# Attention stage of a four-layer kernel: one negated maximum over two banks, layer-normalised rows made by GpSimd, routing statistics and places in other positions, squares of the context in the expert tile loop

### What does this kernel compute?

```python
def _L0_xattn_ref(src, tgt, src_mask, tgt_mask, W_src, b_src, W_tgt, b_tgt, W_out, b_out):
    # B=32 batches, S=128 tokens, 8 heads of 16, source width 256, target width 128
    src_trans = (jnp.einsum('bsf,of->bso', src, W_src) + b_src) * src_mask[:, :, None]
    tgt_trans = (jnp.einsum('btf,of->bto', tgt, W_tgt) + b_tgt) * tgt_mask[:, :, None]
    src_key, src_val = jnp.split(src_trans, 2, axis=2)
    ...
    scores = jnp.einsum('bthd,bshd->bhts', q, k) / np.sqrt(HEAD_DIM)
    scores = jnp.where(src_mask[:, None, None, :] == 0, -jnp.inf, scores)
    attn = jax.nn.softmax(scores, axis=-1)
    tgt_update = jnp.einsum('bhts,bshd->bthd', attn, v).reshape(b, t, OUT_SIZE)
    return jnp.einsum('btf,of->bto', jnp.concatenate([tgt, tgt_update], axis=2), W_out) + b_out

x = x + _L0_xattn_ref(ctx_2048, _layernorm(x), mask, mask, ...)
x = x + _L0_ffn_ref(_layernorm(x), ...)      # 8 experts, each token goes to its best 2, softmax of the two gates
x = x + _L1_xattn_ref(_layernorm(x), ctx_2048, ...)   # has rmsnorm(ctx): squares of the context summed per token
x = x + _L1_ffn_ref(_layernorm(x), ...)      # 8 experts, each takes its best 32 tokens of each batch
```

### What was edited?

The eight PSUM banks become two tensors of four, so that one reduction reads both banks of a batch and writes the negated maximum; the factor 1/4 of the scores goes into the keys (scale of the key copy, and the key bias scaled once). GpSimd makes the normalised rows of groups 2 to 7 by two instructions each of 512 elements a partition; VectorE keeps groups 0 and 1. The routing statistics of a group (moments, mean, variance) move from the end of its own loop body to the next body, after the fourth batch's maximum, which itself moves ahead of keys and place arithmetic. The place matmuls move behind the third batch's multiplication; the slots are therefore given later in the body. ScalarE's exponentials of the fourth batch are split around a copy. The squares of the context move from attention into the tile loop, one in every second tile, and what depends on them (reciprocal root, the weighting of the patches by GpSimd) moves behind that loop.

```diff
+        lower = stack.enter_context(nc.psum_tensor("lower", [128, 4, 4, 128], F32))
+        upper = stack.enter_context(nc.psum_tensor("upper", [128, 4, 4, 128], F32))
+        pb = [(lower, upper)[n // 4][:, n % 4, :, :] for n in range(8)]
@@ TensorE
             def attention(g, following, q, p):
-                turn_probs(g, 0); scores(g, 2); attend(g, 0); turn_probs(g, 1)
-                if p is not None:
-                    pe.wait_ge(Z["v_sb"], g + 1)
-                    places(p)
-                scores(g, 3)
-                if p is not None:
-                    pe.wait_ge(Z["place_done"], p + 1)
+                turn_probs(g, 0); scores(g, 2); attend(g, 0); turn_probs(g, 1); scores(g, 3)
                 if following:
+                    pe.wait_ge(Z["v_sb"], g + 1)
                     keys(g + 1)
                 attend(g, 1)
...
                 attend(g, 2)
+                if following:
+                    pe.wait_ge(Z["q_sb"], g + 2)
+                if p is not None:
+                    places(p)
+                turn_probs(g, 3)
+                if q is not None:
+                    if p is not None:
+                        pe.wait_ge(Z["place_done"], p + 1)
                     routed_T(q)
-                turn_probs(g, 3)
+                attend(g, 3)
                 if q is not None:
                     gates(q)
                     pe.wait_ge(Z["gate_sb"], q + 1)
-                attend(g, 3)
                 shares_T(g)
@@ ScalarE
-                do(kT[:], flat[7], ACT.Identity, bias=bk[:]).then_inc(Z["k_sb"], 1)
+                do(kT[:], flat[7], ACT.Identity, bias=bk[:], scale=HEAD_DIM ** -0.5).then_inc(Z["k_sb"], 1)
...
+            def square(n):
+                act.wait_ge(Z["sq_done"], n)
+                do(sq[:], ctx[:, ds(n, 1), :].rearrange("p a f -> p (a f)"), ACT.Square, accum_out=ctx_ss[:, ds(n, 1)]).then_inc(Z["sq_done"], 1)
...
                 exps(g, 2)
-                if q is not None:
-                    route_norm(q)
+                probs_T(g, 1)
+                if p is not None:
+                    stage(p)
+                if following:
+                    keys(g + 1)
                 if p is not None:
                     odds_of(p)
-                probs_T(g, 1)
-                if following:
-                    keys(g + 1)
+                if q is not None:
+                    route_norm(q)
+                if following:
                     act.wait_ge(Z["lnTo_sb"], g + 1)
                     normed_T(g + 1, 0, 7)
-                probs_T(g, 2); exps(g, 3)
+                exps(g, 3, range(4))
+                probs_T(g, 2)
+                exps(g, 3, range(4, HEADS))
                 if q is not None:
                     routed_T(q)
                 probs_T(g, 3)
-                if c is not None:
-                    squares(c)
...
-                if q is not None:
-                    stage(q)
...
+            with act.Fori(2, TILES // RING - 1) as r:
                 for at in range(RING):
-                    tile_step(i + at, at)
+                    tile_step(r * RING + at, at)
+                    if at % 2:
+                        square(r * 2 + (at // 2 - 2))
@@ GpSimd
+            def tokens(g):
+                rows, to = xs[:, ds(g * GB, GB), :], xn[:, :, :]
+                per_token = lambda t: t[:, ds(g * GB, GB)].rearrange("p (b a) -> p b a", a=1).to_broadcast([S, GB, D])
+                pool.wait_ge(Z["lnT_ps"], g)
+                nc.gpsimd.tensor_tensor(to, rows, per_token(mean), ALU.subtract).then_inc(Z["xn_half"], 1)
+                pool.wait_ge(Z["xn_half"], g - 1)
+                nc.gpsimd.tensor_tensor(to, to, per_token(rstd), ALU.mult).then_inc(Z["xn_done"], GB)
...
+            bias(0)
+            tokens(2); bias(1)
+            tokens(3); bias(2)
+            with pool.Fori(2, NG - 2) as g:
+                send(g - 2); tokens(g + 2); bias(g + 1)
+            send(NG - 4); bias(NG - 1)
+            for p in range(NG - 3, NG):
                 send(p)
...
+            over_groups(pool)(weigh_patches)
@@ VectorE
+            ts(bk[:], bk[:], HEAD_DIM ** -0.5, None, ALU.mult).then_inc(Z["bk_done"], 1)
...
-                for i in range(2):
-                    last = nc.vector.reduce_max(mx[:, b % 2, 4 * i:4 * i + 4], pb[2 * (b % 2) + i][:, :, :], AX)
-                last.then_inc(Z["mx_done"], 1)
-                dve.wait_ge(Z["mx_done"], n + 1)
-                ts(nm[:, b % 2, :], mx[:, b % 2, :], -HEAD_DIM ** -0.5, None, ALU.mult).then_inc(Z["nm_done"], 1)
+                nc.vector.reduce_max(nm[:, b % 2, :], lower[:, 2 * (b % 2):2 * (b % 2) + 2, :, :].rearrange("p i h s -> p (i h) s"), AX,
+                                     negate=True).then_inc(Z["nm_done"], 1)
...
             def attention(g, following, q, p, par):
+                if q is not None:
+                    dve.wait_ge(Z["x_upd"], g)
+                probs_T(g, 1)
+                row_max(g, 3)
+                if q is not None:
+                    route_stats(q); route_sums(q); route_mean(q)
+                if following and isinstance(g, int) and g == 0:
+                    tokens(1)
+                divide(g, 2)
+                if q is not None:
+                    route_var(q)
+                if following:
+                    keys(g + 1)
...
-                if following:
-                    tokens(g + 1)
...
-                divide(g, 2)
...
-                row_max(g, 3)
...
+                divide(g, 3)
                 if p is not None:
-                    halve(p, 1)
+                    place_out(p); halve(p, 1)
+                spread_shares(g)
...
-                route_stats(g)
...
-                route_sums(g)
...
-                route_mean(g)
...
-                route_var(g)
@@ VectorE, behind the tile loop
+            dve.wait_ge(Z["sq_done"], B)
+            ts(ve[:], ctx_ss[:], 1.0 / F, RMS_EPS, ALU.mult, ALU.add).then_inc(Z["ve_done"], 1)
+            rsqrt(1, rctx)
```

More of the change, by code:

```diff
@@ L95, in build @@
         PT = sb("PT", [S, 2, HEADS, S])
-        mx, nm = sb("mx", [S, 2, HEADS]), sb("nm", [S, 2, HEADS])
+        nm = sb("nm", [S, 2, HEADS])
         sums, rinv = sb("sums", [S, GB, HEADS]), sb("rinv", [S, GB, HEADS])
@@ L174, in build @@
         GmTs = over(V[:, :, :, :], "p b h d -> p (b h) d")
-        pb = [stack.enter_context(nc.psum_tensor(f"pb{n}", [128, 4, 128], F32)) for n in range(8)]
+        lower = stack.enter_context(nc.psum_tensor("lower", [128, 4, 4, 128], F32))
+        upper = stack.enter_context(nc.psum_tensor("upper", [128, 4, 4, 128], F32))
+        pb = [(lower, upper)[n // 4][:, n % 4, :, :] for n in range(8)]
         flat = [p[:, :, :].rearrange("p a b -> p (a b)") for p in pb]
@@ L181, in build @@
             stat1 ve_done lnv rs0 nt1 nt2 nt3 rstd_done
-            xn_done lnT_ps lnT_sb lnTo_sb kT_ps k_sb kq q_ps q_sb v_ps v_sb mb S_ps mx_done nm_done exps rinv_done spread_done shares_ps shares_sb
+            xn_done lnT_ps lnT_sb lnTo_sb kT_ps k_sb kq q_ps q_sb v_ps v_sb mb S_ps nm_done exps rinv_done spread_done shares_ps shares_sb
             PTa_ps PTb_ps PTa_sb PTb_sb upd_ps upd_sb out_ps xb x_upd
@@ L186, in build @@
             cnt_all tab_step tab_done tail_done zeros_done xtT_ps xtT_sb h_ps sig_done g_pre g_done glT_ps glT_sb y_ps yt_done
-            odds_done halves_step held row_marks token_rows_done trash_done row_to_done ye_in0 ye_in1 y_acc y_acc2
+            odds_done halves_step held row_marks token_rows_done trash_done bk_done xn_half row_to_done ye_in0 ye_in1 y_acc y_acc2
             sq_done win_done lens_step cum_ps hit_done cnt_ps bound_done cumb_ps pick_done
@@ L447, in attention @@
                 attend(g, 2)
+                if following:
[3 more added lines that the diff above has]
+                turn_probs(g, 3)
                 if q is not None:
-                    if following:
-                        pe.wait_ge(Z["q_sb"], g + 2)
+                    if p is not None:
+                        pe.wait_ge(Z["place_done"], p + 1)
                     routed_T(q)
-                turn_probs(g, 3)
+                attend(g, 3)
                 if q is not None:
@@ L455, in attention @@
                     pe.wait_ge(Z["gate_sb"], q + 1)
-                elif following:
-                    pe.wait_ge(Z["q_sb"], g + 2)
-                attend(g, 3)
                 shares_T(g)
@@ L709, in exps @@
                     last = do(P[:, b % 2, h, :], pb[2 * (b % 2) + h // 4][:, h % 4, :], ACT.Exp,
-                              bias=nm[:, b % 2, h:h + 1], scale=HEAD_DIM ** -0.5,
+                              bias=nm[:, b % 2, h:h + 1],
                               accum_out=sums[:, b, h:h + 1])
@@ L751, in odds_of, with attention @@
                 do(odds[:], dif[:], ACT.Exp).then_inc(Z["odds_done"], 1)
[L753 to L761, removed]
+            def square(n):
+                act.wait_ge(Z["sq_done"], n)
```

(112 more changed lines are left out.)

### Where does the old version spend its time?

The page is one execution under the profiler, slowest core; times in us unless marked ns, Lnnn a source line. Parts: engine busy times, 40 slices in busy tenths (PEclk is TensorE's granted clock), DMA queues, the critical chain, the costliest instruction groups (busy, mean ns, idle before and its releaser), DMA issues.

```text
span 665.4 us, 13279 instructions
## 1 busy us (share of the span) xinstructions
PE 487.7 (73%) x3199; PEld 347.0 (52%) x3200; DVE 411.4 (62%) x1438; ACT 306.5 (46%) x1106; POOL 187.5 (28%) x270
## 2 busy tenths in 40 slices
PE   0476888887887872179999999937486558888884
PEld 0144564554554651135655655512386547877874
DVE  3645976988878756736666666649476346445550
ACT  0154885777767751223443443423552234444431
POOL 2000005163362445625555555520230000000000
PEclk9989998998998975569999999975595579999997
DMA  7890111120101010212222222134000002334333
GB/s 208 282 335 35 48 49 33 48 80 18 62 32 55 24 34 28 70 44 66 67 64 64 71 64 64 56 116 153 0 1 1 0 0 65 92 98 113 92 80 95
DMA packets 56061, 48.33 MB, mean 73 GB/s; under 512 B 6496, under 2 KB 48608, under 8 KB 55904
## 3 DMA queue, kind: packets, MB, share of 16 engines
q1 hardware_dynamic: 51680, 39.01, 20.8%
q0 software_dynamic: 4352, 8.99, 3.9%
HBM read 32.17 MB, written 15.80 MB: 72 GB/s over the span
## 4 chain that ended last, share of the span: by engine, by line
PE 41%; DVE 6%; issue 4%; ACT 4%; POOL 3%; DMA 2%; SPq 0%; DVEq 0%; ACTq 0%; POOLq 0%
PE pb L504 12%; PE pb L649 5%; PE pb L518 4%; PE pb L633 4%; PE pb L621 2%; PE pb L658 2%; POOL sent_rows L961 2%; PE pb L511 2%; PE pb L595 2%; PE pb L566 2%; PE pb L314 1%; PE pb L492 1%; PE pb L580 1%; PE pb L581 1%; DVE P L1597 1%
## 5 line engine op out<-in xcount | busy, mean ns | idle before, releaser
L709 ACT ACTIVATE P<-pb,nm 128x128 f32<-128x128 f32 x256 | 91.0, 413 | 26.9 <-DVE nm L1123 26.9
L504 PE MATMUL pb<-W12T,xtT 128*128 x144 | 83.2, 661 | 10.5 <-DVE gl L1437 8.1
L990 POOL DMA_INDIRECT done_rows<-yt,row_to x72 | 70.8, 983 | 34.9 <-issue 34.9
L961 POOL DMA_INDIRECT sent_rows<-xr_out,slot_now x64 | 63.3, 989 | 20.4 <-issue 20.3
L818 ACT ACTIVATE sig<-pb 128x256 f32<-128x256 f32 x72 | 27.6, 383 | 87.0 <-PE pb L504 87.0
L709 ACT ACTIVATION_READ_ACCUMULATOR P<-pb,nm 128x1 f32 x256 | 65.0, 254 | 0.0
L1435 DVE TENSOR_TENSOR gl<-sig,pb 128x256 f32<-128x256 f32 x72 | 30.3, 421 | 52.7 <-ACT sig L818 52.7
L1120 DVE TENSOR_REDUCE mx<-pb 128x4 f32<-128x512 f32 x64 | 41.1, 684 | 17.7 <-PE pb L370 17.5
L1597 DVE TENSOR_TENSOR P<-Kq,pb 128x512 f32<-128x512 f32 x32 | 22.0, 688 | 46.0 <-ACT Kq L921 45.2
L518 PE MATMUL pb<-W3T,glT 128*128 x288 | 44.1, 276 | 0.1
L335 PE MATMUL pb<-ctxT,WkT 128*128 128x512 f32 x32 | 22.7, 848 | 27.1 <-DVE lift L1066 24.1
(11 more groups left out here) (242 smaller groups left out, 1134.6 us busy)
## 6 DMA issues: line engine op xcount, KB each, us to landing
xt<-sent_rows SPq DMA_DIRECT2D x72, 65.0 KB
ctxT<-in_ctxT SPq DMA_DIRECT2D x8, 512.0 KB, 3.7
ctx<-in_ctx SPq DMA_DIRECT2D x1, 4096.0 KB, 20.5
Kq<-done_rows SPq DMA_DIRECT2D x8, 512.0 KB, 4.0
turned_rows<-V SPq DMA_DIRECT2D x32, 128.0 KB, 2.3
PT<-turned_rows SPq DMA_DIRECT2D x16, 256.0 KB, 3.2
mask_rows<-in_mask_rows SPq DMA_DIRECT2D x8, 256.0 KB, 3.8
W12T<-in_W12T SPq DMA_DIRECT2D x1, 2048.0 KB, 9.8
```

What stands on the lines that cost most here:

```text
L504: mm(flat[2 + at % 2], xtT[:, at % 2, :], W12T[:, ds(e, 1), :, :].rearrange("p a m h -> p (a m h)"), start=True, stop=True).then_inc(Z["h_ ...
L709: last = do(P[:, b % 2, h, :], pb[2 * (b % 2) + h // 4][:, h % 4, :], ACT.Exp, bias=nm[:, b % 2, h:h + 1], scale=HEAD_DIM ** -0.5, accum_o ...
L961: pool.indirect_dma_start(sent_rows, bass.IndirectOffsetOnAxis(ap=slot_now[:, k * GB + b:k * GB + b + 1], axis=0), xr_out[:, k, b, :], Non ...
L990: pool.indirect_dma_start(done_rows, bass.IndirectOffsetOnAxis(ap=row_to[:, at:at + 1], axis=0), yt[:, at % RING, :], None).then_inc(Z[f"y ...
```

### What were the times without the change?

| what | us |
|---|---|
| time, median of 3 runs | 669.46 (667.97 to 670.04) |
| the profiled execution's own time | 667.42 |
| its span | 665.4 |
| copy of the turned rows (lnTo), once in each of 8 groups: first and last start | 45.9 and 231.0 |
| 140 to 175 us, busy: PE, DVE, ACT, POOL | 30.19, 28.20, 25.17, 17.45 of 35 |
| 245 to 280 us, busy: PE, DVE, ACT, POOL | 9.49, 22.91, 5.77, 21.08 of 35 |
| 350 to 530 us, busy: PE, DVE, ACT, POOL | 137.94, 109.69, 71.06, 62.51 of 180 |
| the same stretches, granted TensorE clock | 0.95, 0.50, 0.81 |

### Faster or slower?

Slower: a run takes 1.7% more time than it did.

The changed kernel took 680.59 us (median of 4, 678.38 to 682.13) against 669.31 us for the kernel before: a ratio of 1.0168, 95% interval 1.0134 to 1.0203. It is slower by 1.7%; 655 us was forecast.

The account below looks back on a forecast made before the run. The prediction took attention as bound by engines handing work round in a circle, none full. It summed 12 (attention) + 3 (last sends) - 2 (tile loop) = 13 us, a little more for VectorE's lighter load: 655 us, range 643 to 666.

Parts of the forecast that it names:

- The single maximum brings 0.6 us a group.: In attention: one instruction replaces two reductions and a scaling, 0.2 to 0.3 us less for each exposed maximum, some 0.6 a group.
- The fourth exponentials start about 2 us sooner, I count 1 us net, since places, routing, gates and the shares follow in a chain.: In a group's attention body: fourth maximum and key matmuls move ahead, exponentials about 2 us sooner, part lost, 1 us counted.
- 12 us forecast for attention: In attention: about 1.9 us less a group from maximum, earlier exponentials and squares, over some 6.5 groups.
- Squares leave ScalarE for 0.3 us a group, and cost 2 us in the tile loop.: Four squares leave attention, mostly filling a hole, 0.3 us gained; 32 squares of about 0.65 us cost the tile loop 2.
- The gap ahead of the last sends shrinks by about 3 us.: At the end of routing: GpSimd's 4.23 us idle before its last but one send shrinks by about 3 us.
- The reciprocal root behind the loop is hidden.: Behind the tile loop: the fetch of the rows hides the reciprocal root, so nothing was charged.
- The strongest way to slower: GpSimd's rows come late.: In attention: rows miss their turning by 2 us in 5 groups, squares cost 4 us, about 673 us; slower had chance 0.09.

### Why was the prediction wrong?

**The main cause.** The change puts the gate matmuls of routing behind the fourth batch's multiplication, and the shares, the next group's scores and its exponentials wait for them. With the gates alone put ahead of that multiplication again the changed kernel took 667.34 us instead of 680.59, 13.3 us less, at a ratio of 0.9895 to the kernel before; with the whole order of the bodies put back it took 669.97 us.

A body is counted here from one group's copy to lnTo to the next. The five bodies from the third on show what the late gates took away: 134.4 us in the kernel before, 134.0 in the changed one (101.09 to 235.13 us), 121.2 with the early gates (103.12 to 224.36 us). Two things add up to these 12.8 us. At the full granted clock (2.4 GHz) a body lasts 25.2 to 26.6 us with the late gates and 24.1 to 24.5 with the early ones, 1.5 us on average, some 8 us in five. And in two of the five bodies with late gates the clock falls to 0.50, the level of 1.2 GHz, at the gates or right behind them, once for 7 and once for 3 us: these bodies last 28.7 and 28.0 us, some 5 us more together. With the early gates no fall comes between 97 and 233 us.

The kernel before had falls too, in four of the five bodies, and in three of them one came right behind a wait of 2.0 to 2.2 us for its place matmuls (clock 0.57 to 0.59 in 4 us); the mean clock of the five was 0.94 before, 0.96 with the late gates and 1.00 with the early ones. So the change took the places out of the way and put the gates into it, and its gain in these bodies was lost. The Trainium skill, page "TensorE: Matmul & The Clock Gate", Part 1, says that the throttled state is the default and that activity releases it; the trace agrees in that the clock came back after TensorE had worked almost without a pause (busy 6.71 of 7 us at 0.51).

**The second cause.** Behind the tile loop GpSimd weights all patches in one run of eight instructions, 9.8 us, and VectorE's first adds of fetched rows, two SBUF tiles each, stand still: 5.59 us for two instead of 1.42. With the patches weighted inside the loop instead the kernel took 676.36 us, 4.2 us less. The two causes together (13.3 and 4.2 us) are more than the loss of 11.3 us, as the change also brings a gain.

**A third loss, read from the traces and not tried by itself.** In the second body GpSimd makes rows and adds the bias while VectorE spreads the keys: those four instructions took 3.25 us instead of 1.67, TensorE then waited 2.65 us for VectorE's copy, and the clock was at 0.50 from 84 to 94 us. This body lasted 29.0 us instead of 24.6, 4.4 of the 7.1 us lost ahead of the tile loop. In all five profiled kernels in which GpSimd makes the rows it lasts 28.5 to 30.0 us; in the five in which VectorE makes them 24.6 to 27.7. The early gates do not mend it (28.5 us).

**Step by step.**
- "The single maximum brings 0.6 us a group." Right: alone on the kernel before it gave 664.91 against 670.62 us, a ratio of 0.9908.
- "The fourth exponentials start about 2 us sooner, I count 1 us net, since places, routing, gates and the shares follow in a chain." This is the step that failed. The chain was named and priced at about 1 us of the 2 gained. In two bodies of full clock (at 124.93 us before, at 155.00 after) the fourth maximum does start 1.8 us sooner (3.91 instead of 5.67 us into the body), but its exponentials only 0.5 us sooner (7.84 instead of 8.32), since ScalarE first stages rows, copies keys, waits for VectorE's routing variance and copies the turned rows; and the shares' copy starts 1.25 us later (16.88 instead of 15.63). The term was below zero already at full clock, and no term stood for the clock. Of the 12 us forecast for attention the seven bodies gave nothing: they took 189.9 us instead of 185.0, the third loss above included.
- "Squares leave ScalarE for 0.3 us a group, and cost 2 us in the tile loop." The loop is 0.2 us longer. For attention no run gives the term alone: with squares and patches put back together, 6.9 us were lost ahead of the loop.
- "The gap ahead of the last sends shrinks by about 3 us." It shrank by 1.8 us (4.23 to 2.46), and the last body and the sends together took 3 us more (50.6 to 53.6 us from the last copy to lnTo to the end of the sends), two late transfers at 1.50 instead of 0.96 us among it.
- "The reciprocal root behind the loop is hidden." Right: the fetch of rows begins 4.4 us behind the last tile's result, and 4.3 before. But the patch weighting that moved with it had no term in the sum, and it was the one that cost. A row of the kernel before had shown it: a product of 32 elements a partition at 281.78 us lasted 1.19 us beside GpSimd's patches, where its neighbours took 0.19.
- "The strongest way to slower: GpSimd's rows come late." They did not: where the turning of these rows waited at all, in four bodies, it waited for the key copy (0.3 to 1.1 us). With VectorE making the rows in this order the kernel took 689.6 us, 9 us more, and TensorE waited for them in six bodies. But GpSimd's rows are not free: with VectorE making the rows, and GpSimd running the same two instructions for nobody in four groups, it took 697.38 us, 7.8 us more than without them. The loss to GpSimd came by VectorE standing still, which the sum left out.

What stays open: early gates and patches in the loop were not tried together; the split of the 13.3 us between chain and clock is that of one profiled run of each kernel, and falls can lie elsewhere in another; and why the clock fell in some bodies and not in others that were as idle is not shown.

### What carries over to other kernels?

When several engines hand work round in a circle, look at what stands between the last product of one turn and the first of the next, and keep side work such as routing out of that stretch: a matmul group of 1 us moved by one place cost 13 us here. Price a wait of TensorE twice, once as time and once as the half-speed stretch that may follow it, and look where the clock already falls in the kernel before. Before elementwise work goes to GpSimd, list VectorE's instructions on SBUF tiles that will run beside it, those with two SBUF inputs first; the long run of GpSimd instructions here cost nothing measurable once it was spread over the tile loop (145.0 instead of 144.8 us).

### What did the runs show that was not expected?

- Behind the tile loop of the changed kernel one add of 512 elements a partition took 4.87 us instead of 0.69: it was not released when the GpSimd instruction under way was over, but ended only 0.55 us behind the whole run of back-to-back instructions of some 1.2 us. The Trainium skill, page "SBUF — State Buffer", section "Who interferes with whom", says that a VectorE instruction with two SBUF inputs contends with a GpSimd instruction that reads SBUF; the traces agree in the cases shown (this add, a subtraction of 4 elements a partition at 1.03 us, three small sums at 2.37 us instead of 0.55).
- In the three kernels in which VectorE made the rows in the new order, VectorE sat idle once for 4.1 to 4.4 us ahead of the first copy in a turn of its loop, with nothing in the profile that it waited for ("issue"). The kernels with GpSimd's rows have no such gap in attention. No run tells what it is.
- 32 squares of 0.65 us in the tile loop cost nothing that can be measured: 144.8 us from the first to the last expert matmul instead of 144.6.
